# One exponential moved behind a spectrum, and four tiles attended in other half layers

**Profile.** How to read it: one execution, slowest core, us unless ns; L and a number is a source line. 1 busy time by engine, 2 the same in 40 slices (tenths; PEclk the granted TensorE clock), 3 DMA queues, 4 the chain that set the end, 5 groups by cost and what they waited for, 6 DMA issues and landing times.

```text
span 5657.2 us, 79062 instructions
## 1 busy us (share of the span) xinstructions
PE 3964.6 (70%) x27010; PEld 3355.8 (59%) x27010; DVE 3398.6 (60%) x8726; ACT 1838.5 (32%) x4530; POOL 3667.9 (65%) x3846
## 2 busy tenths in 40 slices
PE   7885688766875887657776777657786686721887
PEld 6774677655764776546665666546675576610565
DVE  0003654677268766576667766577666766586775
ACT  3431343223431443223332333223342333200434
POOL 0000677667567777777777777777777777777654
PEclk8886788777887887778777878868887788755998
DMA  3211333333333233333333243333333233232111
GB/s 111 66 61 52 103 113 112 104 94 108 104 106 104 73 109 107 104 105 113 113 113 105 62 114 109 108 105 113 113 86 104 85 113 113 74 126 53 43 43 31
DMA packets 292406, 534.02 MB, mean 94 GB/s; under 512 B 158448, under 2 KB 217728, under 8 KB 284080
## 3 DMA queue, kind: packets, MB, share of 16 engines
q0 software_dynamic: 122880, 251.90, 17.4%
q1 hardware_dynamic: 169136, 277.09, 15.0%
HBM read 475.61 MB, written 53.10 MB: 93 GB/s over the span
## 4 chain that ended last, share of the span: by engine, by line
POOL 33%; PE 26%; DVE 18%; issue 16%; DMA 4%; ACT 2%; SPq 0%; DVEq 0%; POOLq 0%; ACTq 0%
POOL arena L1768 33%; PE bank L472 4%; PE bank L541 4%; PE bank L499 3%; DVE arena L1487 3%; PE bank L572 2%; PE bank L587 2%; ACT arena L868 2%; PE bank L770 2%; PE bank L781 1%; DMA modes_mixed<-arena 1%; DVE arena L1372 1%; DVE arena L1381 1%; DVE arena L1375 1%; DVE arena L1489 1%
## 5 line engine op out<-in xcount | busy, mean ns | idle before, releaser
L1768 POOL DMA_INDIRECT arena<-in_kvtab,arena x3584 | 3425.0, 956 | 1790.5 <-issue 1091.0
L868 ACT ACTIVATE arena<-bank 128x512 f32<-128x512 f32 (+11 forms) x3652 | 1389.8, 419 | 2931.7 <-PE bank L472 769.1
L472 PE MATMUL bank<-arena 128*64 128x48 f32 x9216 | 814.2, 272 | 45.3 <-ACT arena L868 40.2
L472 PEld LDWEIGHTS bank<-arena 128*64 128x64 f32 x9216 | 796.6, 166 | 82.7 <-issue 82.2
L1489 DVE TENSOR_REDUCE arena<-arena 128x128 f32<-128x2048 f32 x224 | 820.7, 3664 | 33.0 <-DVE arena L1487 0.5
L1487 DVE TENSOR_TENSOR arena<-arena,bank 128x2048 f32<-128x2048 f32 x224 | 511.0, 2281 | 528.0 <-DMA arena<-in_kvtab,arena 518.6
L541 PE MATMUL bank<-arena 96*128 96x256 f32 x2048 | 511.5, 398 | 50.6 <-DVE arena L1250 36.5
L868 ACT ACTIVATE arena<-arena 128x128 f32<-128x128 f32 (+6 forms) x468 | 267.1, 606 | 642.7 <-DVE arena L1275 444.3
L541 PEld LDWEIGHTS bank<-arena 96*128 96x128 f32 x2048 | 391.7, 199 | 120.5 <-DVE arena L1250 30.1
L587 PE MATMUL bank<-arena 128*128 128x48 f32 x3072 | 439.5, 314 | 0.0
L587 PEld LDWEIGHTS bank<-arena 128*128 128x128 f32 x3072 | 437.5, 232 | 0.0
(11 more groups left out here) (220 smaller groups left out, 4875.3 us busy)
## 6 DMA issues: line engine op xcount, KB each, us to landing
arena<-in_fwt SPq DMA_DIRECT2D x32, 4608.0 KB
arena<-in_kvtab,arena POOLq DMA_INDIRECT x3840
modes_mixed<-arena SPq DMA_DIRECT2D x192, 192.0 KB
arena<-modes_mixed SPq DMA_DIRECT2D x96, 384.0 KB
modes_relu<-arena SPq DMA_DIRECT2D x48, 288.0 KB, 2.6
arena<-modes_relu SPq DMA_DIRECT2D x48, 288.0 KB
arena<-in_kvwide SPq DMA_DIRECT2D x4, 2048.0 KB, 17.4
arena<-in_w1bd SPq DMA_DIRECT2D x32, 128.0 KB
```

The source lines that it names most:

```text
L472: last = mm(mixed[64 * g:64 * g + 64, k2, :, y:y + 3], Wv[:, (4 * f + k) * K2 + y, :], Sv[:, 4 * f + k, :, :, y].unsqueeze(2).to_broadcast ...
L868: return A_(o, i, f, **kw)
L1768: nc.gpsimd.indirect_dma_start(KV[:, (h % 4) * 2048 + j * 128:(h % 4) * 2048 + j * 128 + 128], None, T["kvtab"], bass.IndirectOffsetOnAxis ...
```

**Starting point.**

| | before |
|---|---|
| time, median of 3 runs | 5678.92 us (5652.65 to 5679.68) |
| the profiled execution's own time | 5659.01 us |
| its span | 5657.2 us |
| TensorE (PE) busy | 3964.6 us (70%) |
| VectorE (DVE) busy | 3398.6 us (60%) |
| ScalarE (ACT) busy | 1838.5 us (32%) |
| GpSimd (POOL) busy | 3667.9 us (65%) |
| mean granted TensorE clock | 0.788 |
| chain that ended last, by engine | POOL 33%, PE 26%, DVE 18%, issue 16%, DMA 4%, ACT 2% |

**Task.**

```python
def fourier_layer(x, fw_i):                      # four layers, each a residual: h = h + w2(relu(w1(fourier(h))))
    x_ft = jnp.fft.rfft2(x, s=(M, N), norm='ortho')
    lo = jnp.einsum('bixy,ioxy->boxy', x_ft[:, :, :M1, :M2], w_lo)
    hi = jnp.einsum('bixy,ioxy->boxy', x_ft[:, :, -M1:, :M2], w_hi)
    ...
    return jnp.fft.irfft2(out_ft, s=(M, N), norm='ortho')
...
def step(carry, v_prev):                         # a recurrence over the 64 rows of an image
    x_t = X_DECAY * x_state + jax.nn.relu(v_prev @ Dx.T)
    x_t = x_t / jnp.maximum(jnp.sum(jnp.abs(x_t), axis=-1, keepdims=True), L1_EPS)
    a_star = jnp.einsum('bdn,bn->bd', rho, x_t)
    ...
...
kv_scores, indices = _pk(x, Wq_pk, pk_keys)      # 16 of 4096 rows for each of 8 heads
k = jnp.einsum('bnhk,bnhkd->bnhd', kv_scores, keys_table[ind])
v = jnp.einsum('bnhk,bnhkd->bnhd', kv_scores, values_table[ind])
attn = jax.nn.softmax(jnp.where(causal, jnp.einsum('bihd,bjhd->bhij', q, k), neg), axis=-1)
out = jnp.einsum('bhij,bjhd->bhid', attn, v)
...
h = _layernorm(h + _L0_attn_ref(h, ...), axis=-1)
h = _layernorm(h + _L0_ffn_ref(h, ...), axis=-1)
```

**Patch.** On every engine's schedule, `weigh(0, 0)` (ScalarE only) stands behind `begin(1)` and `spectrum(L, 0)`. In chunk 1, layer 1 attends tile 0 in the second half. In chunk 2, tiles 4 and 5 are attended in the second halves of layers 1 and 2 instead of the first halves of layers 2 and 3; tile 6's rows are summed in layer 2 instead of inside the recurrence; layer 3 has no tile.

```diff
             first()
-            weigh(0, 0)
             begin(1)
             spectrum(L, 0)
+            weigh(0, 0)
             front(1, 1, 1, 1)
-            chunk(1, [(None, None, (0, 0), 0), ((0, 0), (2, 0, 2, 1), (1, 1), 0), ((1, 1), (3, 1, 3, 1), (2, 0), 1), ((2, 0), None, None, 1)], 3)
+            chunk(1, [(None, None, (0, 0), 0), ((0, 0), (2, 0, 2, 1), (1, 1), 1), ((1, 1), (3, 1, 3, 1), (2, 0), 1), ((2, 0), None, None, 1)], 3)
             front(4, 0, 0, 2)
-            chunk(2, [((3, 1), (5, 1, 1, 2), (4, 0), 1), idle, ((4, 0), (6, 0, 2, 2), (5, 1), 0), ((5, 1), (7, 1, 3, 2), None, 0)], 6)
+            chunk(2, [((3, 1), (5, 1, 1, 2), (4, 0), 1), ((4, 0), (6, 0, 2, 2), (5, 1), 1), ((5, 1), (7, 1, 3, 2), (6, 0), 1), idle], None)
```

**Effect.** New time over old: 0.994, so faster.

The changed kernel takes 5636.66 us (median of 7 runs, 5626.22 to 5647.46) against 5664.73 us of the kernel before, run on the same chip: ratio 0.994, 95% interval 0.9926 to 0.9955. A second series gave 0.9956 (0.9941 to 0.9971). By the two ratios the change takes off 25 to 34 us, and each ratio has an interval of some 8 us to either side. The two profiled executions differ by 30.6 us: spans 5657.2 and 5626.6. The kernel before had a median of 5678.92 us over the 3 runs known to the prediction, and of 5664.73 us over all 7.

The account below looks back on a forecast made before the run. GpSimd's row gathers and TensorE's mixer layers were taken to bind each other where the change acts. 20 + 50 - 60 gave about 10, up to 20 us gained: 5662 us, range 5632 to 5684.

Parts of the forecast that it names:

- the early part: Chunk 1: with the exponential behind it, the first spectrum starts about 45 us earlier; about 20 us reach tile 3.
- chunk 2's holes: Chunk 2's gathers: attending tile 4 one layer earlier removes a 50 us hole; one of about 60 us opens before tile 7's second half.
- The product with Dy: Near the end of chunk 2's recurrence, at 1823.78 us before: comes about 12 to 18 us earlier.
- the term 50 - 60: Chunk 2's new order: 50 us gained from the closed hole, about 60 us lost to the new one.
- the sum 20 + 50 - 60: Whole change: 20 us from the early part, plus 50 and minus 60 in chunk 2, about 10 us gained.
- the loop's spacing stays after chunk 3: After chunk 3: the loop keeps its spacing, with no further gain or loss.
- The named way to a loss: Chunk 2, layers 1 and 2: stalls, say 15 us each, add up beyond the closed hole; about 5700 us, slower 0.06.

**Why the prediction was only half right.**

**The main cause.** The change gains from two places that add up. The exponential behind the spectrum frees ScalarE, which in the kernel before waited 45.8 us for VectorE to rank tile 0; with that alone the kernel measured 0.9969 of the time before, and with tile 0 moved to a second half as well 0.9966, some 19 us. Chunk 2's new order alone measured 0.9975, some 14 us. Together that is 0.0059 of 5665 us, about 33 us; the two series of the whole change measured 0.994 and 0.9956, 34 and 25 us. Forecast were 5662 us, 17 us below the median known then, with a chance of 0.66 for a change within 0.5%. The first series lies beyond that 0.5%, the second within it.

**Right: the early part.** The prediction put chunk 1's first spectrum 45 us earlier; it came at 556.0 instead of 602.5. It said that some 20 us of that would reach tile 3, since attending tile 0 in a second half gives part back; tile 3's rows came 16.5 us earlier, and tile 5 started on average 17 us earlier in the traces (profiled executions) with both steps of chunk 1 (mean of 1425.9, 1429.8, 1429.9 and 1425.1 against 1443.4, 1446.0 and 1445.5). The gathers' holes (stretches without an issue) of 10 and 16 us in tiles 0 and 2 closed, and a 13 us hole opened in tile 1. The second half for tile 0 earned nothing that the ratios show: without it the ratio was the same, and tile 5 started at 1421.9 in the one trace.

**Right in place: chunk 2's holes.** The prediction had the hole of 50 us before tile 5's second half closed and one of 60 us opened before tile 7's second half. The first closed and the second opened. The product with Dy came 17 us earlier (12 to 18 forecast).

**Wrong: the term 50 - 60, by which chunk 2's new order was to cost 10 us.** Alone it gained some 14 us (5 to 23, from the interval 0.9959 to 0.9992). Both sizes were off. The new hole measured 51.1, 53.1 and 53.2 us in three traces, not 60. The holes that it replaces, those before the second halves of tiles 5, 6 and 7 together, measured 53.2, 55.3, 60.9 and 76.6 us in the four traces of the old order; the 50 was read from one execution, the one with the smallest. In that first pair of traces the term came to about nothing: from tile 5's start to tile 7's second half the kernel before took 458.7 us and the changed one 457.0, so that tile 7's second half started 17.5 + 1.7, about 19 us, earlier and not the 10 of the sum 20 + 50 - 60. Over all traces the old order took 458.7, 459.3, 464.5 and 480.1 us for that stretch, mean 465.7, and the new one 457.0, 455.7 and 454.3 us, mean 455.7: about 10 us gained, and 17 + 10 is 27 of the 25 to 34 us measured. That mean rests much on the 480.1, an execution at a clock of 0.782; without it the term is some 5 us.

The traces show where the stretch goes. In the old order the gathers stop for 51 to 61 us in front of tile 5's second half: it needs tile 5's first sum, which stands behind tile 4's attending in layer 2. Then tile 6's sums and tile 7's row numbers stand inside the recurrence, where TensorE waits 32 to 33 us for VectorE; with the sums ahead of it, 0.7 us. In the new order the gathers run from tile 4 to the middle of tile 7 without a hole, and up to tile 6's last gather the chain of waits holds nothing but them, so most of the stretch has GpSimd's fixed pace. A kernel with the whole change, but in chunk 2 only tile 4 moved, closed the hole of 50 us and opened one of 69 us before tile 6's second half; the stretch took 477.5 us, and the kernel measured 0.9972, no better than with chunk 2's old order. Tile 6's first sum came no earlier there than in the kernel before (1727.6 us against 1727.4; 1642.7 in the changed kernel). So moving tile 4 alone isn't enough. Whether tile 6's sums, tile 5's attending or both must move with it was not separated, nor how far the clock of that execution (0.784) lengthened the 477.5 us.

**Wrong for this pair: that the loop's spacing stays after chunk 3.** Between the first trace of the kernel before and that of the changed one, the stretch from tile 7's second half to tile 27's is 14.7 us shorter (3235.0 against 3220.3). Little of that need be the change: of it, some 6 us are the kernel before's slower issue in that one execution (1.2508 against 1.2485 us over some 2560 gathers), some 7 us are holes that came back in the repeat of the change (7.0 us there), and some 2 us are slow issues. After tile 27, 3.4 us are lost again. In the repeat of the changed kernel the later stretch took 3226.6 us, in the repeat of the kernel before 3234.9, in kernels with one part of the change 3225.9 to 3233.9: the scatter is as large as the difference. So the step from 19.3 us at tile 7 to 30.6 us at the end of these two executions is mostly scatter, and it is luck that this pair comes out close to the measured gain.

**The other side.** The named way to a loss, stalls of 15 us each in layers 1 and 2 of chunk 2, came in part and cost nothing that the chain of waits shows: TensorE waited 10.1 and 16.7 us for the sums of tiles 4 and 5, inside a stretch in which that chain holds only gathers.

**What stays open.** The changed kernel's mean granted clock is a little higher (0.788 over 16 executions, 0.786 over 41 of the kernel before). At 0.788 the kernel before took 5660.6, 5667.7 and 5670.0 us and the changed one 5635.1, 5636.1, 5636.7 and 5644.7, some 28 us less on average, so the whole-run clock isn't the main cause. Whether the change raises it, by fewer idle spells, is not shown.

**What to carry to other kernels.**

Where two engines hold each other up in turn, cost a new order by the stretch between two fixed marks, and over several executions: the old order took 458.7 to 480.1 us and the new 454.3 to 457.0 us for the same work, and the one trace that the forecast used was the cheapest of the old order. Look for an order in which the engine with a constant pace (here GpSimd's issue) runs through. In three traces at clocks of 0.785 to 0.790 that kept the stretch within 3 us; how long it gets at 0.782, where the old order took 480.1 us, no trace shows. And before a producer is moved earlier, look at what stands in program order ahead of it on the same engine: one exponential, waiting for another engine's ranking, held a whole chunk's first spectrum back by 46 us.

**What the runs showed of the hardware.**

The time of one and the same program goes with its mean granted TensorE clock: over 41 executions of the kernel before the correlation is -0.80; the one at 0.791 took 5646.6 us and that at 0.782 took 5687.6 us. Within an execution the clock fell and rose with TensorE's work in these windows of 20 us of the changed kernel around chunk 2's recurrence (columns as in the windows above):

```profile
1720.00:1740.00 20.00, 19.27 (x124) 17.89 (x124) 5.96 (x2) 7.88 (x17) 15.12 (x17) 0.91 0.21 54
1740.00:1760.00 20.00, 5.67 (x43) 4.84 (x42) 8.57 (x5) 1.50 (x4) 15.32 (x16) 0.53 0.21 53
...
1780.00:1800.00 20.00, 19.18 (x208) 16.38 (x206) 1.78 (x6) 4.70 (x19) 15.12 (x16) 1.00 0.40 102
```

In the first, TensorE is busy for 19.27 of 20 us and the granted clock is 0.91. In the next it has 5.67 us of work and the clock is 0.53, nearly all at the lower level (1.2 GHz). In the last it is packed with spectrum products and the clock is 1.00 (2.4 GHz). The Trainium skill's page "TensorE: Matmul & The Clock Gate", in "Part 1: The HAM clock gate", says that the default state is throttled and that activity releases it; these rows agree.

A gather is done for GpSimd before its rows are there: the instruction takes 0.94 us. In the repeat of the kernel before, the last rows of tile 5 hold the chain of waits for 11.56 us from the start of their gather; in the changed kernel tile 6's last rows hold it for 2.54 us:

```profile
1665.74 11.56 DMA arena<-in_kvtab,arena
```

```profile
1745.50 2.54 DMA arena<-in_kvtab,arena
```

In the window from 1640 to 1680 of that repeat the DMA engines are 0.73 busy, 231 GB/s; from 1740 to 1760 in the changed kernel they are 0.21 busy, 53 GB/s. That other transfers delay the rows in the first is likely, but no run isolated it. The Trainium skill's page "Perfetto Trace Analysis", section "DMA Instruction — SWDGE (GPSIMD)", says that such an instruction ends in the profile when its descriptors are written and not when the data has moved; that the rows come after the 0.94 us agrees, the descriptors no row here shows.
